# Triple products of a bank in two groups instead of alternating, with a signal and an eviction for each group

## The edit

The eight matmuls of a bank, first and second products in turn, become four first products and then four second ones. Each group has its own wait for the bank's last eviction and its own signal, so `triples_done` counts two a bank. ScalarE waits for the first group, copies it, waits for the second group, copies it. VectorE's wait for a free buffer still asks for all the matmuls of a half.

```diff
--- before.py
+++ after.py
@@ -602,7 +602,7 @@
                     half = 2 * q + h
                     dst = pairs[half % 2]
 
-                    wait_for(dve, triples_done, i * BANKS_PER_BLOCK + BANKS_PER_HALF * (half - 1))
+                    wait_for(dve, triples_done, i * (2 * BANKS_PER_BLOCK) + 2 * BANKS_PER_HALF * (half - 1))
                     for g in range(G):
                         lanes = slice(EMB * g, EMB * (g + 1))
                         nc.vector.tensor_copy(diag[half % 2][lanes, :, 0:FIELDS, g], x[lanes]).then_inc(half_ready, 1)
@@ -717,13 +717,18 @@
 
                     pe.wait_ge(half_ready, i * (HALVES * HALF_STEPS) + HALF_STEPS * (half + 1))
 
+                wait_for(pe, triples_copied, i * (2 * BANKS_PER_BLOCK) + 2 * (n - 1) - 1)
+                for x in range(BANK_STEPS):
+                    t = BANK_STEPS * s + x
+                    ins = nc.tensor.matmul(
+                        acc_first[n % 2][0:FIRST, FIELDS1 * G * x:FIELDS1 * G * (x + 1)],
+                        pairs[half % 2][:, t, 0:FIRST],
+                        diag[half % 2][:, t, :, :].rearrange("p j g -> p (j g)"), start=True, stop=True)
+                ins.then_inc(triples_done, 1)
+
                 wait_for(pe, triples_copied, i * (2 * BANKS_PER_BLOCK) + 2 * (n - 1))
                 for x in range(BANK_STEPS):
                     t = BANK_STEPS * s + x
-                    nc.tensor.matmul(
-                        acc_first[n % 2][0:FIRST, FIELDS1 * G * x:FIELDS1 * G * (x + 1)],
-                        pairs[half % 2][:, t, 0:FIRST],
-                        diag[half % 2][:, t, :, :].rearrange("p j g -> p (j g)"), start=True, stop=True)
                     ins = nc.tensor.matmul(
                         acc_second[n % 2][0:SECOND, SECOND_FIELDS * G * x:SECOND_FIELDS * G * (x + 1)],
                         pairs[half % 2][:, t, FIRST:COLS],
@@ -905,12 +910,13 @@
 
                     wait_for(act, z_done, through(i, q, 2, -2))
 
-                act.wait_ge(triples_done, i * BANKS_PER_BLOCK + (n + 1))
+                act.wait_ge(triples_done, i * (2 * BANKS_PER_BLOCK) + (2 * n + 1))
                 tokens = slice(BANK_STEPS * G * n, BANK_STEPS * G * (n + 1))
                 nc.scalar.copy(
                     trip1[0:FIRST, :, tokens].rearrange("p j (t g) -> p t j g", g=G),
                     acc_first[n % 2][0:FIRST, 0:BANK_STEPS * FIELDS1 * G].rearrange(
                         "p (t j g) -> p t j g", j=FIELDS1, g=G)).then_inc(triples_copied, 1)
+                act.wait_ge(triples_done, i * (2 * BANKS_PER_BLOCK) + (2 * n + 2))
                 nc.scalar.copy(
                     trip2[0:SECOND, :, tokens].rearrange("p j (t g) -> p t j g", g=G),
                     acc_second[n % 2][0:SECOND, 0:BANK_STEPS * SECOND_FIELDS * G].rearrange(
```

## What the kernel has to compute

```
def _cin_layer(x_prev, x0, W, b):
    return jnp.einsum('bik,bjk,hij->bhk', x_prev, x0, W) + b[None, :, None]
x1 = _cin_layer(inputs, inputs, W1, b1)      # inputs: 2048 x 26 x 32
x2 = _cin_layer(x1, inputs, W2, b2)          # W1: 128x26x26, W2: 128x128x26
z = jnp.sum(jnp.concatenate([x1, x2], axis=1), axis=-1)
h = jnp.concatenate([z, dense_ctx], axis=1)
h = jnp.maximum(h @ W_top1 + b_top1, 0.0)
h = jnp.maximum(h @ W_top2 + b_top2, 0.0)
y = h @ W_top3
```

## Baseline

| | |
|---|---|
| time, median of 3 runs | 532.32 us (531.65 to 533.51) |
| the profiled execution's own time | 533.36 us |
| its span in the trace | 531.6 us |
| TensorE matmul busy | 478.1 us (90%), 4643 instructions |
| TensorE weight load busy (overlaps matmul) | 457.9 us (86%) |
| VectorE busy | 370.3 us (70%) |
| ScalarE busy | 178.1 us (33%) |
| GpSimd busy | 348.5 us (66%) |

### Its profile

The page is one execution under the profiler, slowest core; times in us unless marked ns, Lnnn a source line. Parts: engine busy times, 40 slices in busy tenths (PEclk is TensorE's granted clock), DMA queues, the critical chain, the costliest instruction groups (busy, mean ns, idle before and its releaser), DMA issues.

```text
span 531.6 us, 12359 instructions
## 1 busy us (share of the span) xinstructions
PE 478.1 (90%) x4643; PEld 457.9 (86%) x4643; DVE 370.3 (70%) x1175; ACT 178.1 (33%) x515; POOL 348.5 (66%) x340
## 2 busy tenths in 40 slices
PE   3944746199999999999999999999999999999997
PEld 3524746199999999999999999999999999999996
DVE  5019999968687777869696868686868686848100
ACT  3741731123242424242424242424233232433232
POOL 6777877877776777777777777777777777100000
PEclk9985969589999999999999999999999999999999
DMA  7210014211212021212112121212121212000000
GB/s 211 72 15 12 12 18 111 73 15 19 48 17 49 14 53 12 47 19 40 26 29 38 23 43 20 45 20 45 20 46 19 47 18 49 8 9 6 8 5 2
DMA packets 25031, 18.39 MB, mean 35 GB/s; under 512 B 11023, under 2 KB 22603, under 8 KB 24878
## 3 DMA queue, kind: packets, MB, share of 16 engines
q0 software_dynamic: 10624, 5.46, 9.5%
q1 hardware_dynamic: 14382, 12.61, 7.5%
HBM read 15.48 MB, written 0.01 MB: 29 GB/s over the span
## 4 chain that ended last, share of the span: by engine, by line
PE 79%; DVE 13%; POOL 5%; issue 2%; DMA 1%; ACT 0%; DVEq 0%
PE acc_first L723 21%; PE acc_z L744 17%; PE acc_second L727 15%; PE acc_look L661 6%; PE acc_mlp L804 6%; POOL rows L381 5%; PE acc_z L753 4%; PE acc_mlp L795 3%; PE acc_mlp L796 3%; DVE late L469 2%; DVE diag L608 2%; PE acc_mlp L810 2%; DVE pairs L611 2%; DVE pairs L618 1%; DVE sums L557 1%
## 5 line engine op out<-in xcount | busy, mean ns | idle before, releaser
L381 POOL DMA_INDIRECT rows<-in_tbl,ids_all x332 | 347.7, 1047 | 104.7 <-issue 102.6
L723 PE MATMUL acc_first<-diag,pairs 128*127 128x108 f32 x1024 | 206.7, 284 | 15.5 <-DVE pairs L618 15.5
L723 PEld LDWEIGHTS acc_first<-diag,pairs 128*127 128x127 f32 x1024 | 156.7, 193 | 20.2 <-DVE pairs L618 16.4
L727 PE MATMUL acc_second<-diag,pairs 128*99 128x96 f32 x1024 | 172.5, 251 | 0.0
L727 PEld LDWEIGHTS acc_second<-diag,pairs 128*99 128x99 f32 x1024 | 134.9, 169 | 0.0
L910 ACT COPY trip<-acc_first 127x432 f32<-127x432 f32 x128 | 66.3, 518 | 166.0 <-PE acc_second L727 158.0
L608 DVE COPY diag<-raw 32x416 f32<-32x416 f32 x128 | 72.8, 569 | 52.8 <-PE acc_second L727 49.5
L744 PE MATMUL acc_z<-trip,weights 127*128 127x128 f32 x832 | 99.6, 277 | 1.0 <-ACT weights L876 1.0
L744 PEld LDWEIGHTS acc_z<-trip,weights 127*128 127x128 f32 x832 | 95.3, 192 | 2.1 <-ACT weights L876 1.2
L611 DVE TENSOR_TENSOR pairs<-raw 128x288 f32<-128x288 f32 (+8 forms) x288 | 71.1, 316 | 0.0
L661 PE MATMUL acc_look<-sums 125*128 125x96 bf16 x700 | 35.9, 210 | 14.8 <-DVE sums L557 14.7
(11 more groups left out here) (97 smaller groups left out, 399.3 us busy)
## 6 DMA issues: line engine op xcount, KB each, us to landing
sums<-in_ids_small SPq DMA_DIRECT2D x15, 375.0 KB
rows<-in_tbl,ids_all POOLq DMA_INDIRECT x332
gram<-trip SPq DMA_DIRECT2D x112, 9.0 KB
pairs<-in_L_rec_W SPq DMA_DIRECT2D x1, 1664.0 KB, 6.8
trip<-trip SPq DMA_DIRECT2D x90, 13.5 KB
top<-in_W_top SPq DMA_DIRECT2D x2, 512.0 KB
sums<-in_rows SPq DMA_DIRECT2D x1, 625.0 KB
w_rows<-in_L_rec_W SPq DMA_DIRECT2D x1, 338.0 KB, 7.5
```

Source lines behind the costliest of these rows:

```text
L381: nc.gpsimd.indirect_dma_start(out=rows[t % 2][:, EMB * f:EMB * (f + 1)], out_offset=None, in_=tables[f], in_offset=bass.IndirectOffsetOnA ...
L723: nc.tensor.matmul(acc_first[n % 2][0:FIRST, FIELDS1 * G * x:FIELDS1 * G * (x + 1)], pairs[half % 2][:, t, 0:FIRST], diag[half % 2][:, t, ...
L727: ins = nc.tensor.matmul(acc_second[n % 2][0:SECOND, SECOND_FIELDS * G * x:SECOND_FIELDS * G * (x + 1)], pairs[half % 2][:, t, FIRST:COLS] ...
```

## Forecast, written ahead of the run

TensorE's matmul rate was taken as the bound: grouping saves 8 ns at 384 of 512 steps, 3.1 us at most, a little less for early tiles, with almost nothing for eviction, giving 529.6 us, range 528.2 to 532.3.

## On the chip

New time over old: 0.994, so faster.

| | before | after |
|---|---|---|
| time, median of 6 runs each | 532.34 us | 529.11 us |
| lowest to highest | 531.65 to 533.51 | 528.53 to 530.74 |
| ratio after / before | | 0.994 (95% interval 0.9923 to 0.9957) |
| span of the profiled execution | 531.6 us | 529.0 us |
| from one tile's start to the next on TensorE, tiles with lookups | 27.747 us | 27.493 us |

The kernel became 3.2 us faster, 0.6%. The last two lines of the table are distances between starts on TensorE, taken from the starts in the trace; they repeat from tile to tile and from bank to bank within 0.002 us, so they tell more than the spans of single executions.

A forecast was written before the change was run, and what follows sets the result against it.

The forecast's parts named there:

- That TensorE sets the pace: Steady part: TensorE is busy for the whole of a 30 us stretch, so the rate of the matmuls counts.
- That ScalarE holds nothing up: Bank evictions in the steady part: ScalarE, which evicts the banks, is busy for only 9.69 us of a 30 us stretch.
- The mechanism of the order: Bank matmuls: a pass costs the longer of its own stream and the next weight load; grouping takes 402 ns against 410.
- The rival by which each pass costs its own load alone: Bank matmuls: 2 x (113 + 88) = 402 ns a step in either order, no gain, 532.3 us; chance within 0.3% 0.28.
- One reading given for the mechanism: First to second product starts: 0.20 us behind cross sums, 0.23 us behind a second product, so passes lean on the next load.
- Its size: Grouping in the banks: 8 ns less at three of four steps, 384 of 512, so 3.1 us at most.
- the 8 ns of a turn: First product before a second: 96 ns for its stream of 108 columns against 88 grouped, at 0.89 ns a column.
- The step that failed: Sums reading evicted banks: TensorE idles only 1.0 us before them over the run, so earlier eviction is worth almost nothing.
- The way to slower: New mid-bank wait stops weights loading ahead: 88 ns at 128 banks, 11.3 us, less the gain, 540.5 us; chance slower 0.04.

## Looking back

### Why the prediction was right on the time and wrong on one of its steps

**The main cause.** Two things, of about equal size, made the kernel 3.2 us faster (532.34 to 529.11 us). In the old order a bank turned four times from a first product to a second one; grouped, it turns once, and each turn that goes saves 5 ns: with the order changed alone the kernel took 530.76 us against 532.53 us, and a bank 1.618 us against 1.633 us. The signal for the first half lets the last eviction of a tile end before the sums need it: with the signals changed alone, in the old order, the kernel took 530.64 us, its banks as long as before (1.633 us), and a tile 27.61 us against 27.75 us, because the sums over the triples no longer waited for the tile's last copy, 0.13 us at each of 15 tiles.

**That TensorE sets the pace** was right inside the banks, whose time depends on the order and the widths and not on the signals (1.633 us with the signals changed alone). That ScalarE holds nothing up was right for the waits for free banks and wrong for the last copy of a tile. The window in which TensorE is busy for 30.00 of 30.00 us, before and after, could not show this, since the wait lies inside it.

**The mechanism of the order** was right. The forecast was that a pass costs the longer of its own stream and the weight load behind it, so that a first product's stream (108 columns) in front of a second product's load (99 columns) wastes time at every turn. When the stream was cut to 96 columns, the old order's bank fell from 1.633 to 1.613 us and the new order's, with the same cut, from 1.618 to 1.613 us: the advantage of grouping was gone. The rival by which each pass costs its own load alone, 402 ns a step (two passes of a first product, two of a second) in either order, falls: it met the measured 403 ns as well, but has no gain from the order and none from the narrower stream, and both showed one. A second rival is that a turn between streams of unequal width costs time whatever load stands behind, for the cut made both streams 96 columns wide. The same traces speak against it: the cross sums (128 columns) stand between products of 96 columns there, and their twelve passes and the bank behind them take 2.926 us in either order, which is what twelve passes of the cross sums, eight of a first product and eight of a second one take in the middle of their own kind (12 x 111.7 + 8 x 110.8 + 8 x 87.5 ns = 2.927 us). The Trainium skill, "TensorE: Matmul & The Clock Gate", section "Back-to-back issue gap", says that in a stream of loads and matmuls the spacing is set by both operations together; these runs agree, with 20 ns a bank for a shorter stream at unchanged loads. One reading given for the mechanism was no evidence, though: the starts of a first product and its second are 0.20 us apart behind the cross sums and 0.23 us behind a second product, but with the stream cut to 96 columns, where no turn wastes time, they are still 0.195 and 0.222 us apart.

**Its size** was too large. The sum had 8 ns for each of three turns in four, 24 ns a bank and 3.1 us at most. Measured were 15 ns a bank (1.633 to 1.618 us), 5 ns a turn, and 1.8 us for the kernel with the order alone. The term that was mis-sized is the 8 ns of a turn. It came from an estimate of 0.89 ns a column, the cost of a pass of 128 columns divided by 128, used for stream and load alike; the sum it made for a step, 410 ns, already stood over the measured 403 ns. The starts in the trace of the kernel before and of the grouped one show that a pass is not proportional to its columns: passes with 99, 127 and 128 weight columns follow their own kind every 87.5, 110.8 and 111.7 ns, about 0.83 ns a column and 5 ns a pass. A turn adds 5 ns to the 87.5 ns, so the estimate for the stream of 108 columns from these runs is 92.5 ns and not 96 ns.

**The step that failed** is that the earlier eviction "is worth almost nothing". It was read from the idle time of the matmuls before the sums, 1.0 us in the whole run. But the sums did wait, 0.13 us at each of 15 tiles; with the signals changed alone the kernel gained 1.9 us. The wait was out of sight there because a matmul's bar in the trace is about 277 ns long while passes follow each other every 112 ns: a gap of 0.13 us fits under the bar of the pass before. The Trainium skill, "Perfetto Trace Analysis", section "Tensor Engine Instruction (MATMUL, LD_WEIGHTS)", says that the profiler estimates the end of a TensorE instruction and does not observe it; this case agrees, since the bars show no gap where the distance between starts, below, has one. Three other views did show it. The matmuls' starts, over a stretch that has the wait inside: from the network result ahead of the sums to the one in their middle it took 3.96 us before (377.16 to 381.12), 3.82 us after (375.91 to 379.73) and 3.82 us with the signals alone (374.46 to 378.29, which is 3.83 by these rounded figures), for the same 34 passes. These are the rows before, after and with the signals alone:

```profile
377.16 1.08 PE L804 MATMUL acc_mlp<-late,top 128*128 128x128 f32 x8
378.11 3.17 PE L744 MATMUL acc_z<-trip,weights 127*128 127x128 f32 x26
381.12 0.39 PE L804 MATMUL acc_mlp<-late,top 128*128 128x128 f32 x2
```

```profile
375.91 1.08 PE L809 MATMUL acc_mlp<-late,top 128*128 128x128 f32 x8
376.83 3.07 PE L749 MATMUL acc_z<-trip,weights 127*128 127x128 f32 x26
379.73 0.50 PE L809 MATMUL acc_mlp<-late,top 128*128 128x128 f32 x3
```

```profile
374.46 1.08 PE L806 MATMUL acc_mlp<-late,top 128*128 128x128 f32 x8
375.38 3.07 PE L746 MATMUL acc_z<-trip,weights 127*128 127x128 f32 x26
378.29 0.39 PE L806 MATMUL acc_mlp<-late,top 128*128 128x128 f32 x2
```

Right at the wait these starts show little, 0.95 us from the network result to the sums before and 0.92 us after, since before, the first pass of the sums is recorded as started at 378.11, when its weights only begin to load. The second view is the weight loads: from the network result's first load to that of the sums it took 1.04 us before and 0.89 us after, and before, the sums' first load started some 0.05 us after ScalarE's last copy had ended. The third is the profile page's own line for these weight loads, which the prediction did not weigh: 2.1 us idle, of which 1.2 us were put down to one early wait. The other 0.9 us are 15 gaps of 0.06 us, so even this row shows less than half of the 0.13 us; it is 2.0 to 2.1 us in every kernel with the late signal and 1.1 to 1.2 us in both with the early one. These are its lines, before and with the signals alone:

```profile
L744 PEld LDWEIGHTS acc_z<-trip,weights 127*128 127x128 f32 x832 | 95.3, 192 | 2.1 <-ACT weights L876 1.2
```

```profile
L746 PEld LDWEIGHTS acc_z<-trip,weights 127*128 127x128 f32 x832 | 95.4, 192 | 1.1 <-ACT weights L878 1.1
```

**The way to slower**, that a wait in the middle of a bank stops weights from being loaded ahead, did not come about: with one wait a bank and with two, the grouped bank takes 1.618 us, and its first pass of a second product starts 111 ns after the pass ahead of it, as in the old order, where no wait stands there.

So the forecast of 529.6 us met 529.11 us by two errors that nearly cancelled: 3.1 us at most for the order, which gave 1.8 us, and nothing for the eviction, which gave 1.9 us. By the forecast's own sum 529.11 us was out of reach, since 3.1 us at most leaves 529.2 us, and the range went down to 528.2 us without a term for it. That the time was met is luck.

### What to carry to other kernels

Where weight loads and short streams alternate on TensorE, put matmuls of the same widths together, so that a long stream stands before a long load; here there was something to gain only where a stream was longer than the load behind it (108 columns over 99; at 96 over 99 nothing). An eviction that holds up no bank can still be what TensorE waits for at the end of a tile, so signal each part as it is done; look for that wait in the distance between starts over the whole stretch and in the idle time of the weight loads, since a matmul's bar hides a shorter gap (here 0.13 us under bars of 0.28 us). And when a candidate model meets a measured rate, see whether a rival meets it too: a change of one width tells them apart.

### What the runs showed that was not expected

Two copies that follow one another on ScalarE overlap in the trace: before, the second starts 0.41 us after the first, which lasts 0.52 us. In the kernel after, the second copy has to wait for its products and starts most often 0.695 us after the first, so they overlap no longer and ScalarE's busy time rose from 178.1 to 193.5 us while the copies themselves took the same time (518 and 283 ns before, 519 and 278 ns after). It is not the wait as such: with the signals alone a wait stands there too, its products are done in time, the copies start 0.42 us apart, and ScalarE is busy for 183.3 us.

The early part of the kernel differs from execution to execution by more than the change is worth. The third tile started at 135.81 us before, 136.71 us after, 135.02 us with the order alone, 134.20 us with the signals alone, 137.91 us in the old order with the narrower stream and 135.38 us in the new order with it. TensorE's granted clock from 47 to 137 us was 0.82, 0.82, 0.83, 0.83, 0.79 and 0.82 of full speed in these, so the latest start goes with the lowest clock and the earliest with the highest; whether the clock is the cause was not tried. The kernel after started its third tile 0.9 us later than the one before, which is why the two profiled spans differ by only 2.6 us: from that start to the end it was 3.5 us shorter.

VectorE's waits changed their name without an effect on the time: for free buffers behind TensorE they fell from 49.5 to 15.9 us, and for gathered rows they rose from 24.9 to 85.5 us. GpSimd's gathers took 1110 ns each after and 1047 ns before, and 1088 to 1109 ns in the four experiments; the distance from tile to tile on TensorE stayed constant within 0.002 us in each kernel all the same. What lengthened the gathers stays open.
